# Graph attention layer: ScalarE copies products ahead of casts and statistics, low halves come a round later

### Which function is being tuned?

```python
q, k, v = ((h @ W + b).reshape(n, 4, 512) for W, b in ((Wq, bq), (Wk, bk), (Wv, bv)))
alpha = einsum('ehc,ehc->eh', q[dst], k[src]) / sqrt(512)
ex = exp(alpha - segment_max(alpha, dst)[dst])
attn = ex / segment_sum(ex, dst)[dst]
agg = segment_sum(attn[:, :, None] * v[src], dst).reshape(n, 2048)
x_attn = agg + h @ Wskip + bskip
y = x_attn @ Wlin + blin + x_attn[:, :512]
out = x + gamma * (y - mean(y)) / sqrt(var(y) + 1e-5) + beta
```

### Which lines change?

Within a round, ScalarE now copies the products of `WORK[r + 1]` ahead of that round's casts of high halves and ahead of the sums and squares of `x`. Before the rounds it takes the first product (the bias rows `uw`) ahead of the cast of the fifth matrix. In `LO_AT` the low halves of matrices that are cast in round 0 or later move one round later. VectorE reads a window's number of groups with a `reg_load` and a `snap` in the place of `value_load`.

```diff
-LO_AT = [-1] * HIS + [at + 1 for at in HI_AT[HIS:]]
+LO_AT = [-1] * HIS + [at + 1 + (at >= 0) for at in HI_AT[HIS:]]
...
+            take(WORK[0][0])
             split_hi(HIS - 1)
-            for item in WORK[0]:
+            for item in WORK[0][1:]:
                 take(item)
...
                      wbank[r % 2][:, 0:kw * SB], ACT.Ln, bias=tiny[:, :], scale=COUNT_SCALE
                                      ).then_inc(logs_done, 1)
-                for n, at in enumerate(HI_AT):
-                    if at == r:
-                        split_hi(n)
-                for t in range(NT):
-                    if r == SUMS_AT + t // 3:
-                        sum_of_x(t)
-                    if r == SQUARES_AT + t // 3:
-                        sum_of_squares(t)
...
                 for item in WORK[r + 1]:
                     take(item)
+                for n, at in enumerate(HI_AT):
+                    if at == r:
+                        split_hi(n)
+                for t in range(NT):
+                    if r == SUMS_AT + t // 3:
+                        sum_of_x(t)
+                    if r == SQUARES_AT + t // 3:
+                        sum_of_squares(t)
...
+            packed_reg = dve.alloc_register("dve_packed")
 
             def one_hots(w):
-                both = dve.value_load(win_range[0:1, 0, w:w + 1], min_val=1, max_val=CH * PACK - 1)
+
+                dve.reg_load(packed_reg, win_range[0:1, 0, w:w + 1])
+                both = dve.snap(packed_reg, min_val=1, max_val=CH * PACK - 1)
                 dve.reg_mov(chunk_reg, both // PACK)
```

### What does the profiler show before the change?

How to read it: one execution, slowest core, us unless ns; L and a number is a source line. 1 busy time by engine, 2 the same in 40 slices (tenths; PEclk the granted TensorE clock), 3 DMA queues, 4 the chain that set the end, 5 groups by cost and what they waited for, 6 DMA issues and landing times.

```text
span 989.6 us, 14619 instructions
## 1 busy us (share of the span) xinstructions
PE 978.7 (99%) x5017; PEld 816.2 (82%) x5017; DVE 617.0 (62%) x910; ACT 326.7 (33%) x475; POOL 86.6 (9%) x147
## 2 busy tenths in 40 slices
PE   9999999999999999999999999999999999999997
PEld 6888888888788888788888888888888888888886
DVE  6998988346466666573455656545555662566766
ACT  5455765223122222232222223222222332323342
POOL 3001110005000000010000001011000000050240
PEclk9999999999999999999999999999999999999999
DMA  9796743321244444331333234133233300523334
GB/s 317 245 335 193 239 151 122 112 98 67 86 147 141 137 150 157 112 111 53 96 105 105 84 101 153 42 90 102 86 85 99 105 0 0 180 81 105 105 99 136
DMA packets 79171, 122.03 MB, mean 123 GB/s; under 512 B 8416, under 2 KB 59866, under 8 KB 74519
## 3 DMA queue, kind: packets, MB, share of 16 engines
q1 hardware_dynamic: 54246, 98.20, 30.8%
q10 hardware_dynamic: 23184, 13.38, 5.0%
q0 software_dynamic: 1696, 9.90, 2.9%
HBM read 71.45 MB, written 23.78 MB: 96 GB/s over the span
## 4 chain that ended last, share of the span: by engine, by line
PE 95%; ACT 1%; DMA 1%; DVE 1%; SPq 1%; issue 1%; DVEq 0%; ACTq 0%
PE wps L89 17%; PE wps L90 17%; PE wps L91 17%; PE sps L90 9%; PE sps L91 9%; PE sps L89 9%; PE wbank L807 3%; PE prod L89 3%; PE prod L90 2%; PE prod L91 2%; PE bps L89 1%; PE bps L91 1%; PE bps L90 1%; DMA raw<-in_Wl 1%; PE sps L1149 0%
## 5 line engine op out<-in xcount | busy, mean ns | idle before, releaser
L90 PE MATMUL sps<-hT_lo,qt_hi 128*128 128x512 f32 (+1 forms) x480 | 168.7, 351 | 0.0
L91 PE MATMUL sps<-hT_hi,qt_lo 128*128 128x512 f32 (+1 forms) x480 | 168.4, 351 | 0.0
L89 PE MATMUL sps<-hT_hi,qt_hi 128*128 128x512 f32 (+1 forms) x480 | 168.1, 350 | 0.0
L89 PE MATMUL wps<-g_hi,pt_hi 128*128 128x512 f32 (+1 forms) x400 | 156.3, 391 | 0.9 <-DVE pt_lo L1331 0.9
L90 PE MATMUL wps<-g_lo,pt_hi 128*128 128x512 f32 (+1 forms) x400 | 156.2, 390 | 0.0
L91 PE MATMUL wps<-g_hi,pt_lo 128*128 128x512 f32 (+1 forms) x400 | 155.8, 389 | 0.0
L1303 DVE CUSTOM_DVE_ANT_0 sps<-sps,logs_in 128x1250 f32<-128x1250 f32 x40 | 58.7, 1468 | 110.4 <-PE sps L91 96.0
L1196 ACT CAST pt_hi<-by_col 128x768 fp32r<-128x768 f32 x80 | 57.8, 728 | 179.8 <-DMA by_col<-blocks 151.7
L1315 DVE STREAM_TRANSPOSE blocks<-probs 128x768 f32<-128x768 f32 x80 | 101.5, 1299 | 18.0 <-ACT probs L1181 18.0
L1331 DVE TENSOR_TENSOR pt_lo<-by_col,pt_hi 128x768 fp32r<-128x768 f32 x80 | 67.0, 838 | 72.6 <-ACT pt_hi L1196 72.0
L89 PEld LDWEIGHTS sps<-hT_hi,qt_hi 128*128 128x128 f32 x480 | 90.6, 189 | 14.1
(11 more groups left out here) (242 smaller groups left out, 1448.5 us busy)
## 6 DMA issues: line engine op xcount, KB each, us to landing
logs_in<-log_counts SPq DMA_DIRECT2D x40, 625.0 KB, 3.9
by_col<-blocks SPq DMA_DIRECT2D x80, 96.0 KB, 2.4
by_col<-blocks ACTq DMA_DIRECT2D x80, 96.0 KB, 2.7
log_counts<-logs_in SPq DMA_DIRECT2D x10, 625.0 KB, 3.1
log_counts<-log_round SPq DMA_DIRECT2D x26, 235.5 KB, 4.2
by_col<-blocks SPq DMA_DIRECT2D x80, 64.0 KB, 2.3
by_col<-blocks ACTq DMA_DIRECT2D x80, 64.0 KB, 2.3
raw<-in_Wv SPq DMA_DIRECT2D x4, 1024.0 KB, 9.0
```

Of the source, the lines that this page charges most:

```text
L89: nc.tensor.matmul(out, l_hi, r_hi, start=start, stop=False, skip_group_check=True)
L90: nc.tensor.matmul(out, l_hi, r_lo, start=False, stop=False, skip_group_check=True)
L91: return nc.tensor.matmul(out, l_lo, r_hi, start=False, stop=stop, skip_group_check=True)
```

### How fast was the old version?

| what | value |
|---|---|
| median of 3 runs | 990.52 us (990.42 to 992.2) |
| the profiled execution | 991.36 us, its span 989.6 us |
| granted TensorE clock, mean | 0.999 |
| PE matmuls busy | 978.7 us, 99% of the span |
| DVE busy | 617.0 us, 62% |
| ACT busy | 326.7 us, 33% |
| chain that ended last | PE 95%, ACT 1%, DMA 1%, DVE 1% |

### Faster or slower?

About level: a run takes 0.2% more time than it did.

| | kernel before | changed kernel |
|---|---|---|
| median of 22 executions each | 991.2 us (989.75 to 993.19) | 992.89 us (991.35 to 997.48) |
| ratio to the kernel before | | 1.002, 95% interval 1.0012 to 1.0029 |
| the profiled execution | 991.36 us, span 989.6 us | 995.22 us, span 993.4 us |
| PE, DVE and ACT busy | 978.7, 617.0, 326.7 us | 981.1, 618.4, 326.4 us |
| granted clock, mean | 0.999 | 0.997 |

What follows compares the result with a forecast made beforehand. The prediction took TensorE to bound the first 177 us, the only stretch the change acts in. From 990.5 us it took 0.6 us for removed copy waits and nothing for the register load: 989.9 us, range 989.0 to 991.3 us.

Steps and rivals of the forecast that it cites:

- VectorE is not what TensorE waits for: First 177 us: shorter VectorE gaps ahead of its comparisons (7.1 us in 19 gaps) were counted as no gain for TensorE.
- What the copies first bring: First 177 us: removing two TensorE waits for ScalarE's copies, about 0.9 us at best, counted as 0.6 us.
- The wait of a product for its bank: At 117.08 us the next product waits for ScalarE's copy behind three squares; its removal was priced at 0.43 us.
- the copy of the bias rows: TensorE's wait for ScalarE's copy of the first product, 0.6 us in the chain; its removal was priced at most 0.5 us.
- The forecast gain of 0.6 us: Gain counted for both removed copy waits together, out of about 0.9 us at best.
- the case that was given 0.80 (within 0.2%): Chance 0.80 that the changed kernel's time stays within 0.2%: no measurable change.
- the one that was given 0.11 (slower by more): Chance 0.11 that the changed kernel is slower by over 0.2%.
- The low halves, named as the strongest way to a slower kernel: A VectorE low half, 2.29 us, queues between comparisons TensorE needs soon, or comes too late for head 3's first value product.
- moving them a round later answers the later casts: Casts behind copies could make VectorE wait longer for high halves (at most 2.3 us before); later low halves answer that.
- The way priced at 994.5 us: Two stalls from low halves queued or late, at 2.3 us each less the 0.6 us gain, would give 994.5 us.
- The register load, counted as nothing: The plain load shortens VectorE's gaps ahead of comparisons, 7.1 us in 19 gaps; no gain in time was counted.

### Why was the prediction wrong?

The main cause of the measured time: the change puts ScalarE's squares of `x` behind its copies of products. VectorE computes the variances from them in round 15 and stood there 4.3 us for the last square; the one-hots of round 16 come behind the variances in its program, so TensorE stood 2.0 us in three waits, and its granted clock then fell. With VectorE's variances moved one round later and all else of the change kept, VectorE's wait, TensorE's three waits and the fall of the clock were gone and the kernel took 990.33 us, 0.9993 of the kernel before (interval 0.9984 to 1.0002), where the change as made took 1.002 (interval 1.0012 to 1.0029). With only the sums and squares moved in the kernel before, it took 993.89 us, 1.0025 (interval 1.0013 to 1.0036), and TensorE again stood 2.0 us. With the squares yet a round later VectorE stood 7.8 us, TensorE 4.6 us, and the time was 997.52 us.

**"VectorE is not what TensorE waits for": this step failed.** The prediction said so of VectorE's gaps ahead of its one-hots, and its sum held nothing for any wait of TensorE for VectorE. The changed trace has 2.0 us of TensorE's idle time for VectorE's one-hots, a round 16 that is 2.53 us longer and, behind it, the lower clock. The step was read from the trace of the kernel before, where TensorE hardly waits for one-hots, and carried over to a kernel in which VectorE would itself wait. The prediction asked of the casts when they would come, and never of the squares, though the diff moves both and the variances take their results one round after. The numbers were in the trace of before: the last square ended at 118.28 us and the variances started at 120.16 us, a slack of 1.9 us. In the changed trace the square ended at 120.27 us, though the round before it had ended 1.26 us earlier than in the kernel before, and VectorE, with one low half (2.28 us) moved out of the way, was free at 116.05 us. The slack of 1.9 us became a lack of 4.2 us.

**What the copies first bring was right in kind and set too low for the one wait.** The wait of a product for its bank was priced at 0.43 us, its idle time as a matmul; round 15 became 0.72 us shorter. Idle time understates such a gap: a matmul stands in the profile for 0.39 us, but the next one normally starts after 0.23 us. The two starts around this wait lay 0.81 us apart (116.27 to 117.08 us), 0.58 us more than usual, and the next two came 0.12 us later than usual, together 0.70 us. In the same way the three waits for one-hots, 2.03 us of idle time, made their round 2.53 us longer. The wait for the copy of the bias rows went too. What that gave is not shown: the rounds began 0.80 us earlier in the changed trace, but 0.76 us earlier also where only the sums and squares were moved and that copy was not, so the time before the rounds varies by as much. The trace of the kernel before alone has a wait of TensorE there of 0.7 us for another copy of ScalarE, which is in none of the other five. The forecast gain of 0.6 us was the size of what the kernel with the later variances showed (990.33 against 990.93 us), but the interval there reaches past 1. The sum also started from 990.5 us, the median of three executions; that of 22 was 991.2 us, so 0.7 us of the 3.0 us by which the forecast of 989.9 us fell short comes from there. The ratio of 1.002 lies on the border between the case that was given 0.80 (within 0.2%) and the one that was given 0.11 (slower by more).

**The low halves, named as the strongest way to a slower kernel, were not it.** The prediction also said that moving them a round later answers the later casts, and that holds. In the changed kernel VectorE waited 7.3 us in three waits for high halves, where it had waited 4.1 us in three, and TensorE's waits for one-hots are all in the round behind the variances. With the low halves in their old rounds and the rest of the change kept, VectorE waited 22.2 us in five waits for high halves, up to 7.3 us each, TensorE stood 8.7 us for one-hots and their issue, and the kernel took 1003.06 us, 1.0113 of the kernel before. The move is a needed part of the change and not a cost. The way priced at 994.5 us, a low half that comes too late or queues between one-hots, named the right engine but the wrong work; that the median came within 1.6 us of it is luck.

**The register load, counted as nothing, showed no cost.** Idle time of VectorE put down to "issue" ahead of its one-hots fell from 7.1 us in 19 gaps to 1.7 us in 4. The kernel with the later variances has the plain load and is not slower. No run changed the load alone, so any small gain from it is not told apart.

**The clock was left out of the sum.** TensorE's record before its clock fell is three bursts of six short matmuls (0.58 us each) with 0.44, 0.79 and 0.80 us of idle time ahead. From 126 to 130 us the granted clock read 0.59 and 0.56, and long matmuls started 0.43 us apart in the place of 0.23 us: the 1.2 GHz level and not the 2.4 GHz one, until about 129.8 us. That made round 17 longer by 1.63 us (8.45 in the place of 6.82 us). The Trainium skill, page "TensorE: Matmul & The Clock Gate", section "Wait — 56ns, not 53.3ns?", has matmuls of 512 columns start 426.7 ns apart at the lower clock and 215.7 ns at the higher; the 0.43 us here agrees, and the 0.23 us is a little over.

So the profiled execution adds up: -1.98 us up to the end of round 15, +2.53 us for the waits, +1.63 us for the clock, and +1.6 us in the second stage, together +3.8 us. The median moved by less, 1.7 us (992.89 less 991.2), as that execution was one of the slower ones: 22 of them went from 991.35 us, at a mean granted clock of 0.999, to 997.48 us, at 0.994. The time goes with the clock: the four executions with a mean granted clock of 0.999 took 991.35 to 992.42 us, the seven with 0.997 or less 993.62 to 997.48 us. This fits a fall of the clock that is shorter or absent in some of them and longer in others, but only one of each kernel left a trace, so where it fell in the others is argued and not shown.

What stays open is the 1.6 us in the second stage. There the changed kernel's trace has two waits of TensorE for low halves of the attention weights, 1.9 us together, where the kernel before has one of 0.9 us; that explains 1.0 us of it. The kernel with only the sums and squares moved also has two, 1.5 us together, and a second stage longer by 0.8 us. The kernels with the later variances, the later squares and the unmoved low halves each have only the one of 0.9 us, and a second stage within 0.3 us of that of the kernel before. Why the second wait comes in some traces is not known.

### What carries over to other kernels?

When a change moves work behind something on one engine, list every result of the moved work, not only the large ones: who takes it, when it was ready, and when that taker reached its wait. A wait ahead of 0.17 us of arithmetic can hold up all that stands behind it in the same in-order program, here the one-hots that keep TensorE going. If the slack is smaller than the move, move the taker as well, as was done for the low halves and was missed for the variances; there it takes one changed number.

### What did the runs show of the hardware that was not expected?

- The first VectorE instruction that needs a register load does not start at once when the wait ahead of it ends. From the end of the last square to the next one-hot's start it was 1.17 us and 1.05 us with the plain load (120.27 to 121.44 us, 123.62 to 124.67 us), and 1.79 us with the former load (119.93 to 121.72 us); the last is a single case, in which a low half also ran until 120.58 us, so the two loads are not compared by it. Without a wait ahead it was hidden: the one-hot started 0.08 us after the variances (120.16 to 120.24 us). So a wait that the profile does not show as idle time at all, as with only the sums and squares moved, can still cost more than a microsecond at the next register load.
- A wait of an engine does not show in its busy time. VectorE's busy time rose only from 617.0 to 618.4 us. The Trainium skill, page "Perfetto Trace Analysis", section "Summary: the profiler window per engine type", puts a VectorE instruction's time in the wait queue outside what is reported of it; the trace agrees, with 0.17 us for the variances in both kernels, though VectorE had stood 4.25 us ahead of them in one.
- The same clock level came after differently spread waits: three of 0.44 to 0.80 us in the changed kernel, and one of 3.86 us followed by 0.52 and 0.24 us with the squares a round later, where the clock read 0.78 already from 126 to 128 us and 0.50 from 128 to 130 us. With the low halves in their old rounds, waits of 0.91 and 1.00 us, each ahead of six short matmuls, were followed by the lower clock too (0.50 from 76 to 78 us), but waits of 0.77 and 0.71 us in the same position, ahead of 129.83 and 131.13 us, were not: the clock read 1.00 from 130 to 140 us.
